# Scatter one-hots of two edge layers: kept in DRAM and loaded, in place of compared again

**Profiler page.** The page is one execution under the profiler, slowest core; times in us unless marked ns, Lnnn a source line. Parts: engine busy times, 40 slices in busy tenths (PEclk is TensorE's granted clock), DMA queues, the critical chain, the costliest instruction groups (busy, mean ns, idle before and its releaser), DMA issues.

```text
span 1945.3 us, 60150 instructions
## 1 busy us (share of the span) xinstructions
PE 1587.7 (82%) x24760; PEld 1488.4 (77%) x24763; DVE 1622.4 (83%) x2238; ACT 964.0 (50%) x1166; POOL 339.0 (17%) x209
## 2 busy tenths in 40 slices
PE   3346766467769889899999999999899999999995
PEld 2335655356669889888898998989788998989895
DVE  8889999799963443557999999999679999999996
ACT  0100000155531101026777777777567777777774
POOL 0000000000000000002333333333213333333332
PEclk9988778789989889879999999999899999999997
DMA  2000000000000000013434443443134334443441
GB/s 67 0 1 2 0 0 0 19 0 0 0 1 1 2 1 1 2 36 135 148 136 149 147 149 136 144 150 141 52 121 151 140 139 149 147 143 140 150 147 48
DMA packets 37941, 150.44 MB, mean 77 GB/s; under 512 B 10863, under 2 KB 11703, under 8 KB 37869
## 3 DMA queue, kind: packets, MB, share of 16 engines
q1 hardware_dynamic: 37869, 149.39, 21.7%
HBM read 146.48 MB, written 2.89 MB: 77 GB/s over the span
## 4 chain that ended last, share of the span: by engine, by line
issue 45%; PE 21%; DVE 18%; POOL 12%; ACT 2%; DVEq 1%; POOLq 0%; DMA 0%; ACTq 0%
POOL arena L989 12%; PE ps L1195 11%; DVE l L1423 4%; PE ps L1176 2%; DVE arena L664 2%; DVE arena L668 2%; PE ps L1289 2%; DVE arena L656 1%; DVE arena L598 1%; PE ps L1260 1%; PE ps L427 1%; DVE arena L590 1%; PE ps L1212 1%; PE ps L1179 1%; PE ps L1308 0%
## 5 line engine op out<-in xcount | busy, mean ns | idle before, releaser
L1308 PE MATMUL ps<-arena 128*128 128x128 bf16 x7500 | 729.1, 219 | 62.4 <-DVE arena L1686 62.4
L1311 PE MATMUL ps<-arena 128*128 (+1 forms) x5700 | 630.6, 219 | 0.0
L989 POOL TENSOR_TENSOR arena<-arena 128x576 f32<-128x576 f32 x200 | 336.4, 1682 | 1575.9 <-DVE arena L1674 1575.9
L1308 PEld LDWEIGHTS ps<-arena 128*128 128x128 bf16 x7500 | 493.4, 98 | 97.8 <-DVE arena L1686 61.2
L1311 PEld LDWEIGHTS ps<-arena 128*128 128x128 bf16 x5700 | 400.8, 98 | 1.3
L1119 ACT ACTIVATE arena<-arena 128x1152 f32<-128x1152 f32 x200 | 244.1, 1220 | 6.3
L1117 ACT ACTIVATE arena<-arena 128x1152 f32<-128x1152 f32 x200 | 244.0, 1220 | 6.4
L1115 ACT ACTIVATE arena<-ps 128x576 f32<-128x576 f32 x200 | 136.0, 680 | 222.2 <-DVE arena L1662 222.2
L1195 PE MATMUL ps<-gs,arena 128*128 128x192 bf16 x2500 | 223.8, 252 | 25.7 <-DVEq L1511 25.7
L1195 PEld LDWEIGHTS ps<-gs,arena 128*128 128x128 f16 x2500 | 215.7, 101 | 28.9 <-DVEq L1510 26.4
L1323 PE MATMUL ps<-arena 128*128 128x192 bf16 x1900 | 206.1, 254 | 13.0 <-POOL arena L989 13.0
(11 more groups left out here) (217 smaller groups left out, 1432.7 us busy)
## 6 DMA issues: line engine op xcount, KB each, us to landing
arena<-lane_rows SPq DMA_DIRECT2D x150, 672.0 KB, 3.9
arena<-lane_rows SPq DMA_DIRECT2D x50, 800.0 KB, 4.1
xh<-in_x SPq DMA_DIRECT2D x1, 781.2 KB
out_x<-xh SPq DMA_DIRECT2D x1, 781.2 KB
lane_rows<-gs SPq DMA_DIRECT2D x1, 550.0 KB
slots<-tab SPq DMA_DIRECT2D x1, 475.0 KB, 2.9
slots<-tab SPq DMA_DIRECT2D x1, 391.0 KB, 3.6
arena<-in_dst SPq DMA_DIRECT2D x1, 390.6 KB
```

Source lines behind the costliest of these rows:

```text
L989: g.tensor_tensor(part(j % 2, n, 2), part(j % 2, n, 1), top(part(j % 2, n, 1)), ALU.subtract).then_inc(s_r2, 1)
L1308: t_.matmul(o, w_, PQ[:, b, 1, k, :], start=i == 0 and k == 0, stop=False)
L1311: last = t_.matmul(o, osT[:, u, ne + t, :], r, start=False, stop=k == 2)
```

**Old kernel.**

| | before |
|---|---|
| median of 3 runs | 1943.37 us (1943.14 to 1948.66) |
| profiled execution, its span | 1947.13 us, 1945.3 us |
| TensorE matmul busy | 1587.7 us, 82% |
| VectorE busy | 1622.4 us, 83% |
| ScalarE busy | 964.0 us, 50% |
| GpSimd busy | 339.0 us, 17% |
| DMA traffic | 150.44 MB, mean 77 GB/s |

**Task.**

```
h = relu(layernorm(x)); x = x + GCN(h)     # four graph convolutions, 64 -> 128 -> 64 -> 128 -> 64
h = relu(layernorm(x)); x = x + CG(h)      # two edge layers

GCN layer: out = segment_sum((h @ W)[src] * dinv[src] * dinv[dst], dst) + b     # with self-loops
edge layer: z = concat(h[dst], h[src])                                          # per edge, 128 channels
            m = sigmoid(z @ Wf + bf) * softplus(z @ Ws + bs)
            h = relu(h + segment_sum(m, dst))
```

**Change tried.** The count stage makes the destination one-hots of every group anyway. It now has four buffers in place of two (`ao[j]`, one for each group of a block, laid over `l1`, `extra` and a joined tensor `both`), and after each compare the destination part is stored to a DRAM tensor `dst_onehots` of 25 x 38 x 128 x 128 bf16. In the edge layers `ohd` has four buffers, and each group's part is loaded from DRAM; the compare of VectorE, the doubled lanes `dlp` and the tensor of lanes they came from go away. The clearing of `extra` comes after the last compare and its store.

```diff
@@ sync engine, count stage
-            sp.dma_start(dst_lanes_kept, dl).then_inc(s_dls, 16)
+            def kept(a, j):
+                t, n = tiles(j)
+                return dst_onehots[bass.ds((a * TB + t) * (P * P), n * (P * P))].rearrange("(p e) -> p e", p=P)
+            def store(a, j):
+                ne, n = group_rows(j)[1], tiles(j)[1]
+                sp.wait_ge(s_aoh, a * GA + (j + 1))
+                sp.dma_start(kept(a, j), ao[j][:, ne:ne + n, :].rearrange("p t d -> p (t d)")).then_inc(s_ast[j], 16)
+            for j in range(GA):
+                store(0, j)
+            with sp.Fori(0, B - 1) as p:
+                for j in range(GA):
+                    store(p + 1, j)
@@ sync engine, edge layers
+                def load_dst(a, j):
+                    n = tiles(j)[1]
+                    if w or not (isinstance(a, int) and a == 0):
+                        sp.wait_ge(s_scf, a * GA + (w * NG + j - 1))
+                    sp.dma_start(ohd[:, j, 0:n, :].rearrange("p t d -> p (t d)"), kept(a, j)).then_inc(s_hd[j], 16)
...
                 with sp.Fori(0, B - 1) as p:
                     for j in range(GA):
                         load(p + 1, j)
+                        load_dst(p if j < 2 else p + 1, (j + 2) % GA)
@@ tensor engine, scatter
-                    pe.wait_ge(s_oh2, a * GA + (w * NG + j + 1))
+                    pe.wait_ge(s_hd[j], a * 16 + (w * B + 1) * 16)
@@ vector engine, count stage
             def onehots(a, j):
-                dve.wait_ge(s_aps, a * GA + (j + 1))
-                v.tensor_tensor(ao[:, u, 0:n, :].rearrange("p e (l j) -> p e l j", j=2), over2(iota_h[:, 0:P], n),
+                if not isinstance(a, int):
+                    dve.wait_ge(s_aps, a * GA + (j - 1))
+                    dve.wait_ge(s_ast[j], a * 16)
+                v.tensor_tensor(ao[j][:, 0:n, :].rearrange("p e (l j) -> p e l j", j=2), over2(iota_h[:, 0:P], n),
...
-            c.up(v.memset(extra[:, :, :], 0.0))
             c.up(v.memset(arena[:, B * B * L:ARENA], 0.0))
             dve.wait_ge(s_aev, NG + 2)
+            for j in range(GA):
+                dve.wait_ge(s_ast[j], 16 * B)
+            c.up(v.memset(extra[:, :, :], 0.0))
@@ vector engine, edge layers
-                    dve.wait_ge(s_dll, 16)
-                    c(v.tensor_copy(dlp, dle.unsqueeze(2).broadcast_to([P, ST, 2])))
...
                     v.tensor_tensor(part(u, n, 1), part(u, n, 0), top(part(u, n, 0)), ALU.subtract).then_inc(s_r, 1)
-                    v.tensor_tensor(ohd[:, u, 0:n, :].rearrange("p t (d j) -> p t d j", j=2), over2(iota_h[:, 0:P], n),
-                                    dlp[:, bass.ds(a * TB + t0, n), :].unsqueeze(2).broadcast_to([P, n, C, 2]), ALU.is_equal).then_inc(s_oh2, 1)
```

More of the change, by code:

```diff
@@ L81, in gnn_kernel @@
     lane_rows = nc.dram_tensor("lane_rows", (B * ROW * P,), bf16, kind="Internal").ap()
-    dst_lanes_kept = nc.dram_tensor("dst_lanes_kept", (P, ST), bf16, kind="Internal").ap()
+    dst_onehots = nc.dram_tensor("dst_onehots", (ST * P * P,), bf16, kind="Internal").ap()
     ctx = ExitStack()
@@ L210, in gnn_kernel @@
         PQ = carve(2 * B * 3 * H, bf16).rearrange("p (b e k h) -> p b e k h", e=2, b=B, k=3)
-        dle = carve(ST, bf16)
-        dlp = carve(2 * ST, bf16).rearrange("p (t j) -> p t j", j=2)
         lbc = carve(2 * (NE + MT) * P, bf16).rearrange("p (u e) -> p u e", u=2)
         osT = carve(2 * (NE + MT) * P, bf16).rearrange("p (u e l) -> p u e l", u=2, e=NE + MT)
-        ohd = carve(2 * MT * P, bf16).rearrange("p (u t d) -> p u t d", u=2, t=MT)
+        ohd = carve(GA * MT * P, bf16).rearrange("p (j t d) -> p j t d", j=GA, t=MT)
         ew = carve(2 * 6 * MT * C, f32).rearrange("p (u k e) -> p u k e", u=2, k=6)
@@ L230, in gnn_kernel @@
         lxd = gs[:, :, :, :].rearrange("p b k c -> p (b k c)")[:, 0:2 * B * ROW].rearrange("p (e j) -> p e j", j=2)
-        ao = l1[:, :, :].rearrange("p b h -> p (b h)").bitcast(bf16).rearrange("p (u e l) -> p u e l", u=2, l=P)
         w1 = sb("w1", [C, H], f32)
@@ L249, in gnn_kernel @@
         ovl = sb("ovl", [P, 2], f32)
-        hTa = sb("hTa", [C, DB * P], f32)
-        hTb = sb("hTb", [P, DB * P], f32)
+        both = sb("both", [P, DB * (P + H + P)], f32)
+        hTa = both[0:C, DB * (P + H):DB * (P + H + P)]
+        hTb = both[:, 0:DB * P]
         sumc = sb("sumc", [P, DB, C], f32)
         degp = sumc[:, :, :].rearrange("p b c -> p (b c)")[:, 0:NG]
-        hidc = sb("hidc", [P, DB, H], f32)
+        hidc = both[:, DB * P:DB * (P + H)].rearrange("p (b h) -> p b h", b=DB)
         shared = hidc[:, :, :].rearrange("p b h -> p (b h)")[:, 0:B * PAIRS].rearrange("p (g a k) -> p g a k", a=5, k=PAIRS)
@@ L259, in gnn_kernel @@
         ovm = sb("ovm", [P, H], f32)
+        l1h = l1[:, :, :].rearrange("p b h -> p (b h)").bitcast(bf16)
+        AOH = (NE - 2 + GT) * P
+        ao = [l1h[:, 0:AOH], extra[:, :, :].rearrange("p b c -> p (b c)").bitcast(bf16)[:, 0:AOH],
+              both.bitcast(bf16)[:, 0:AOH], l1h[:, AOH:AOH + (NE + MT) * P]]
+        ao = [v.rearrange("p (e l) -> p e l", l=P) for v in ao]
         l1w = l1[0:L, :, :].rearrange("p b h -> p (b h)")
@@ L302, in gnn_kernel @@
         s_fp = sem("s_fp")
-        s_fr = sem("s_fr")
-        s_fq = sem("s_fq")
         s_fu = sem("s_fu")
@@ L315, in gnn_kernel @@
         s_fb = sem("s_fb")
-        s_hold = sem("s_hold")
         s_c = sem("s_c")
@@ L770, in gnn_kernel @@
         s_r2 = sem("s_r2")
-        s_oh2 = sem("s_oh2")
         s_red = sem("s_red")
-        s_ae = sem("s_ae")
         s_lxd = sem("s_lxd")
@@ L810, in gnn_kernel @@
         s_act = sem("s_act")
-        s_sg = sem("s_sg")
         s_sgm = sem("s_sgm")
@@ L847, in gnn_kernel @@
         s_or = sem("s_or")
-        s_dls = sem("s_dls")
-        s_dll = sem("s_dll")
+        s_ast = [sem(f"s_ast{j}") for j in range(GA)]
+        s_hd = [sem(f"s_hd{j}") for j in range(GA)]
         s_fin = sem("s_fin")
@@ L951, in _ @@
                 if w == 0:
-                    sp.wait_ge(s_dls, 16)
-                    sp.dma_start(dle, dst_lanes_kept).then_inc(s_dll, 16)
+                    for j in range(GA):
+                        sp.wait_ge(s_ast[j], 16 * B)
                 for i, W in enumerate((Wf, Ws)):
@@ L971, in _ @@
                     load(0, j)
+                    load_dst(0, j - 2)
                 with sp.Fori(0, B - 1) as p:
@@ L974, in _ @@
                         load(p + 1, j)
+                        load_dst(p if j < 2 else p + 1, (j + 2) % GA)
+                for j in range(2, GA):
+                    load_dst(B - 1, j)
             sp.wait_ge(s_fin, 1)
@@ L1175, in counts @@
                     at = u * 1024 + (e // 2) * P
-                    t_.matmul(psf[:, at:at + P], ao[:, u, e, :], ao[:, u, ne + t, :], start=e % 2 == 0, stop=e % 2 == 1)
+                    t_.matmul(psf[:, at:at + P], ao[j][:, e, :], ao[j][:, ne + t, :], start=e % 2 == 0, stop=e % 2 == 1)
                 n = tiles(j)[1]
                 for t in range(n):
-                    last = t_.matmul(psf[:, u * 1024 + 1023:u * 1024 + 1024], ao[:, u, ne + t, :], onesb[:, :], start=t == 0, stop=t == n - 1)
+                    last = t_.matmul(psf[:, u * 1024 + 1023:u * 1024 + 1024], ao[j][:, ne + t, :], onesb[:, :], start=t == 0, stop=t == n - 1)
                 last.then_inc(s_aps, 1)
@@ L1322, in scatter @@
                     for t in range(n):
-                        last = t_.matmul(ps[:, 6 + ua, 0:3 * C], ohd[:, u, t, :], message(u, t), start=j == 0 and t == 0, stop=j == GA - 1 and t == n - 1)
+                        last = t_.matmul(ps[:, 6 + ua, 0:3 * C], ohd[:, j, t, :], message(u, t), start=j == 0 and t == 0, stop=j == GA - 1 and t == n - 1)
                     last.then_inc(s_scf, 1)
@@ L1413, in _ @@
             c.wait()
-            dve.wait_ge(s_dls, 16)
             dve.wait_ge(s_lt, 1)
@@ L1666, in closing @@
                     u = j % 2
-                    t0, n = tiles(j)
+                    n = tiles(j)[1]
                     f = a * GA + (w * NG + j + 1)
```

**Effect.** Change in run time: -1.6%.

The kernel after takes 1914.3 us (median of 4 runs, 1913.98 to 1914.35) against 1945.74 us of before (median of 4 runs): a ratio of 0.9838, 95% interval 0.9819 to 0.9856.

The account below looks back on a forecast made before the run. The prediction took a ring of ScalarE and VectorE steps to pace the edge layers, with VectorE sometimes late, and VectorE to limit the count stage. 1943.4 - 28 + 3 = 1918 us, range 1898 to 1942 eight times in ten.

Parts of the forecast that it names:

- The ring: Edge layers: ScalarE's Abs, Exp, Ln, then VectorE's max-add and bounding release the next Abs; compare outside, so not all 157 us gained.
- The size, 28 us: Edge layers: gain of about 0.2 us a group, 40 us in 200, taken as 28 us where VectorE stays late.
- The count stage hides its stores: Count stage: eight store packets per queue engine need about 1.4 us, under a compare's 1.55 us, with four buffers.
- the way to slower: Count stage: store packets half as long again need 2.1 us a group, adding 58 us, ending near 1973 us; slower 0.12.
- The 3 us after the last compare: End of count stage: clearing of extra and the last store come after the last compare, adding 3 us.
- The loads hide: Edge layers: one-hot loads are asked for some three groups ahead, so they add no time.
- The sum, 1918 us: Whole kernel: 1943.4 us before, less 28 us in the edge layers, plus 3 us after the last compare.

**Why the prediction was right, and where its terms were off.**

The main cause: VectorE no longer makes the 786 ns compare in each of the 200 edge groups, and a ring of steps on ScalarE and VectorE keeps most of the 157.2 us that this frees. Put back alone, with loads and stores kept, the compare brings the time from 1914.3 to 1943.5 us, the time before within 0.14%.

- **The ring** held: ScalarE's Abs, Exp and Ln of a group, then VectorE's max-add (max(x, 0) added to the logarithm) and its bounding of the next group's input, then the next Abs; the compare was to count only where it makes the max-add late. The compare took 157.2 us of VectorE, and the span fell by 32.8 us; the wait of the max-add for ScalarE rose from 46.1 to 153.8 us. Half of the compare put back cost 8.3 us, the other half 20.9 us: work inside the slack is nearly free. How late the max-add started after Ln's end accounts for the times: 30.4 us over the 200 groups before the change, 2.6 us after it, 11.4 us with half of the compare. With Abs cut by 0.46 us a group the kernel after fell by 57.0 us to 1857.3 us, which shows that the ring, and not TensorE, set the pace after the change.
- **The size, 28 us**, came out, but partly by luck. It was read as the wait before Abs falling from its mean, 1.06 us, to 0.86 us in every group, 40 us in all, and was cut to 28 us, without a sum for the cut, for the groups with a block's sums or a loop's branch, where VectorE was to stay late. Measured over both layers the wait fell from 222.2 to 193.8 us, 28.4 us, and the two layers shrank by 31.3 us. But the gain lies in just those groups: of the 30.4 us by which max-adds were late before the change, 26.2 us stood in the third group of each block, the one behind the sums and the branch, and 2.6 us were left there. The second and fourth groups had nothing to gain. The mean stayed above 0.86 us for other reasons: the first Abs of each layer waits 7.6 and 6.7 us, and that of a group of 11 tiles at least 0.98 us.
- **The count stage hides its stores** held, with room: the estimate was 0.18 us a packet, eight for each DMA engine, 1.4 us of the 1.55 us of a compare. The stage's DMA share of 0.51 over 156 us gives 0.51 x 16 x 156 / 12,800 rows = 0.10 us a row of a store. The mean that the estimate went by was that of larger packets, 3.9 KB each (149.39 MB in 37,869), where a row of a store has 2.3 or 2.8 KB; so the way to slower (stores at half as long again as that mean, 1973 us) was far off.
- **The 3 us after the last compare**, added for the last store and for clearing the sums' buffer behind it, failed: the reduction that follows starts at 553.19 us against 553.31 us. From the end of the last compare to it the path grew by 1.8 us (2.42 to 4.22 us) and not by 3, since the clearing and a wait of 0.73 us for ScalarE's last eviction had stood there before. And the 100 compares took 2.3 us less (155.9 to 153.6 us), which the sum put at nothing; why they did was not tested.
- **The loads hide** held: with 192 of 200 left out the time was 1914.2 us, against 1914.3 us.

The sum, 1918 us, was 3.7 us above the measured 1914.3 us, and that it came so near is in part luck. It started from 1943.4 us, the median of three runs of the kernel before, where four gave 1945.7 us. As a gain it was 25 us against the 31.4 us measured: 3 us of the difference are the term that failed, and 3 us the size of what the edge layers gained.

What the prediction did not say is how far the kernel before was itself held by the ring: with Abs shortened it gained 38.7 us, and the compare is worth 50.4 us with the shortened ring and 31 us with the full one.

**What to carry to other kernels.**

Before work is taken off a busy engine, follow one turn of the loop through all engines and add up only the steps that release one another; work outside that ring is worth just the time by which it makes a step of the ring late. The size is read from how late that step starts after the end of the step that should release it, added up over the groups: 30.4 us here, of which the change took 27.8 us, for a gain of 31 us. The mean wait ahead of the ring's first step less its shortest is a rougher measure: it gave 40 us. The trace tells the next limit too: after such a change the freed time stands as a new wait, here 108 us of the max-add for ScalarE, and that names the step to shorten next. A constant that is made once and used several times can be kept in DRAM when its load is asked for groups ahead: here 60 MB more of loads cost nothing that could be measured.

**What the runs showed of the hardware.**

GpSimd's subtraction became faster though nothing of it was changed: 1682 ns each with the compare on VectorE, 1200 ns without it, 1681 ns with the compare put back and 1332 ns with half of it. Both start when VectorE's subtraction ends, so they ran side by side. From the whole compare to half of it the compare got shorter by 351 ns (786 to 435 ns) and the subtraction by 350 ns. The subtraction's rows before and after:

```profile
L989 POOL TENSOR_TENSOR arena<-arena 128x576 f32<-128x576 f32 x200 | 336.4, 1682 | 1575.9 <-DVE arena L1674 1575.9
...
L1012 POOL TENSOR_TENSOR arena<-arena 128x576 f32<-128x576 f32 x200 | 240.0, 1200 | 1639.5 <-DVE arena L1698 1639.5
```

The Trainium skill, page "SBUF — State Buffer", section "Who interferes with whom", states that a VectorE instruction with two inputs in SBUF contends with a GpSimd instruction that reads SBUF; the compare has two such inputs (`iota_h` and the lanes), and the trace agrees. It bought no time here: the scatter waited 13.0 us for GpSimd before and 12.6 us after.

TensorE's busy time holds more than its matmuls need. In a stretch of 410 us of edge layer 2 of the kernel after it was busy 391.94 us in 6,414 matmuls, 61.1 ns each; with Abs done for the first tile of a group only, 379.82 us in 6,314 in a stretch of 380 us, 60.2 ns each. That is about 1 ns for each of the 15,100 matmuls of the edge layers, some 14 us; it would account for that run gaining 57.0 us where the wait before the gather, 45.1 us, seemed the most to be had. The matmuls themselves were no shorter, 219 ns by the mean of the gather in both; they overlap, and what differs is how often TensorE stopped for VectorE before a gather, 100 times against 4. That each stop adds the end of a matmul that no next one overlaps is argued and not shown: no run took it by itself.
